# Starting the last layer's experts on 19 full tiles of thirteen batches, and dispatching the last three batches beside them

**Profile.** One profiled execution on the slowest core, in us unless ns is written; L12 is line 12 of the kernel. 1 busy time (PEld: TensorE's weight loads), 2 busy tenths in 40 slices (PEclk: granted clock), 3 DMA queues, 4 the chain that ended last, 5 costly groups with the idle time before them and its releaser, 6 DMA issues. The chain is left out here.

```text
span 1318.8 us, 29604 instructions
## 1 busy us (share of the span) xinstructions
PE 1117.2 (85%) x10133; PEld 832.0 (63%) x10133; DVE 788.3 (60%) x2314; ACT 660.1 (50%) x1416; POOL 559.9 (42%) x857
## 2 busy tenths in 40 slices
PE   2999999995799999985699985999999992399990
PEld 1555555543688888874588873555555551399990
DVE  3566666653477777764465644566777652377773
ACT  2366666654566666631334332466666651266650
POOL 3433333102665556521532303235777647155551
PEclk9999999997899999997799995799999995699995
DMA  4643344300555555540990004333333301122216
GB/s 138 211 148 128 143 126 152 115 35 17 185 188 189 188 185 186 186 151 18 352 329 3 1 1 136 114 115 122 130 130 130 130 19 33 45 72 73 73 55 201
DMA packets 96931, 163.34 MB, mean 124 GB/s; under 512 B 10616, under 2 KB 69184, under 8 KB 90320
## 3 DMA queue, kind: packets, MB, share of 16 engines
q1 hardware_dynamic: 86608, 141.60, 32.1%
q0 software_dynamic: 8672, 19.07, 5.0%
q10 hardware_dynamic: 1504, 0.79, 0.2%
HBM read 81.88 MB, written 79.00 MB: 122 GB/s over the span
## 5 line engine op out<-in xcount | busy, mean ns | idle before, releaser
L580 DVE TENSOR_REDUCE a_seg_max<-a_ring 128x6 f32<-128x768 f32 (+1 forms) x256 | 219.4, 857 | 120.8 <-PE a_ring L814 118.9
L498 ACT ACTIVATE a_probs<-a_ring 128x768 f32<-128x768 f32 (+1 forms) x256 | 183.6, 727 | 150.0 <-PE a_ring L824 149.9
L356 POOL TENSOR_TENSOR a_qk_rows<-a_qk,a_qk_rows 128x256 fp32r<-128x256 f32 x64 | 45.4, 730 | 257.0 <-ACT a_qk_rows L471 257.0
L814 PE MATMUL a_ring<-a_strips 31*128 31x256 f32 x1024 | 138.9, 349 | 5.0 <-DMA a_strips<-strip_scratch 5.0
L824 PE MATMUL a_ring<-a_strips 32*128 32x256 f32 x1024 | 130.2, 332 | 4.3 <-DMA a_strips<-a_neg_max_t 4.2
L844 PE MATMUL a_o_ps<-a_probs,a_v_aug 128*32 128x128 f32 (+2 forms) x2048 | 126.9, 320 | 0.9 <-ACT a_o_t L504 0.8
L814 PEld LDWEIGHTS a_ring<-a_strips 31*128 31x128 f32 x1024 | 82.4, 197 | 69.2 <-issue 61.9
L787 PE MATMUL a_ring<-a_mask_s,ident_bf 128*128 128x256 bf16 (+1 forms) x512 | 111.1, 301 | 1.0 <-ACT a_xt L460 1.0
L796 PE MATMUL a_ring<-a_mask_t,ident_bf 128*128 128x256 bf16 (+1 forms) x512 | 104.1, 286 | 8.2 <-DVE a_seg_max L580 5.6
L2153 POOL DMA_INDIRECT returned<-ffn_y_rows,ffn_back_index x78 | 74.8, 959 | 82.5 <-DVE ffn_y_rows L2247 70.3
L1236 POOL DMA_INDIRECT moa_q_pick<-query_rows,moa_q_index x64 | 63.4, 991 | 79.6 <-issue 71.1
(11 more groups left out here) (337 smaller groups left out, 2995.8 us busy)
## 6 DMA issues: line engine op xcount, KB each, us to landing
a_strips<-strip_scratch SPq DMA_DIRECT2D x32, 1024.0 KB, 4.9
strip_scratch<-a_qk_rows SPq DMA_DIRECT2D x96, 256.0 KB, 2.8
slots<-blank SPq DMA_DIRECT2D x8, 2210.0 KB, 20.7
query_rows<-moa_q_rows SPq DMA_DIRECT2D x32, 512.0 KB, 2.9
moa_masks<-mask_scratch SPq DMA_DIRECT2D x16, 1024.0 KB, 5.4
moa_band_in<-band_scratch SPq DMA_DIRECT2D x32, 192.0 KB, 2.6
ffn_slot_in<-slots SPq DMA_DIRECT2D x39, 130.0 KB, 2.3
band_scratch<-moa_band SPq DMA_DIRECT2D x16, 256.0 KB, 3.3
```

Of the source, the lines that this page charges most:

```text
L498: act.activation(probs[u % 2][:, lo:lo + 2, :], ring[slot_of["t", u, half]][:, :, cfg.t_at:cfg.t_at + W], ACT.Exp, scale=scale).then_inc(p ...
L580: dve.tensor_reduce(seg_max[:, lo:lo + 2, u % GROUPS, :], src, mybir.AxisListType.X, ALU.max, negate=True).then_inc(s_reduced, 1)
L814: mm = pe.matmul(s_ps[:, j, (1 - late) * SEQ:(2 - late) * SEQ], rows[:, 0, late * P:(late + 1) * P], rows[:, 1, :], start=False, stop=(lat ...
```

**Old kernel.**

| | us |
|---|---|
| median of three executions | 1322.47 |
| the profiled execution | 1320.64 |
| its span | 1318.8 |
| PE busy | 1117.2 |
| DVE busy | 788.3 |
| ACT busy | 660.1 |
| POOL busy | 559.9 |
| span start to last slot scatter begun | 1124.49 |
| mean granted TensorE clock | 0.928 |

**Reference program.**

```python
def _L1_ffn_ref(x, Ws, bs, Wg, Wu, Wd):
    logits = xt @ Ws + bs
    topk_w, topk_idx = jax.lax.top_k(logits, K)
    topk_w = jax.nn.softmax(topk_w, axis=-1)
    combine = jnp.sum(jax.nn.one_hot(topk_idx, E, dtype=xt.dtype) * topk_w[..., None], axis=1)
    g = jnp.einsum('td,edf->tef', xt, Wg)
    u = jnp.einsum('td,edf->tef', xt, Wu)
    h = jax.nn.silu(g) * u
    y = jnp.einsum('tef,efd->ted', h, Wd)
    out = jnp.einsum('ted,te->td', y, combine)
...
    x = x + _L1_attn_ref(_layernorm(x, axis=-1), L1_attn_W_attn, L1_attn_b_attn, L1_attn_W_proj, L1_attn_b_proj)
    x = x + _L1_ffn_ref(_layernorm(x, axis=-1), L1_ffn_Ws, L1_ffn_bs, L1_ffn_Wg, L1_ffn_Wu, L1_ffn_Wd)
```

**Patch.** Dispatch within the attention phase covers the first 13 batches, and the phase ends 12 steps earlier. The first list of tiles holds 19 tiles, all of them full by the counts of 13 batches. The last three batches (6 tiles of 128 rows) are normalised, routed and scattered by instructions that stand between those of the expert tiles; a second list, from the full counts, names the other 20 tiles. SyncE loads tile 19 after the late scatters. There are 31 more semaphores in `gated_experts`. Shortened to its core:

```diff
+EARLY = 13
+LATE = (BATCH - EARLY) * HALVES
+FIRST_TILES = -(-(2 * EARLY * SEQ - EX * (SPAN - 1)) // SPAN)
...
-        steps = range(-9 if dispatch is None else -10, UNITS + LEAD + (4 if dispatch is None else 17))
+        steps = range(-9 if dispatch is None else -10, UNITS + LEAD + (4 if dispatch is None else 5))
...
-            return dp is not None and 0 <= d < BATCH
+            return dp is not None and 0 <= d < EARLY
...
-                sp.wait_ge(dispatch.scattered[i], 16 * 2 * HALVES * ((BATCH - 1 - i) // ROW_SETS + 1))
+                sp.wait_ge(dispatch.scattered[i], 16 * 2 * HALVES * ((EARLY - 1 - i) // ROW_SETS + 1))
             for i in range(SLOT_TILES):
+                if i == FIRST_TILES:
+                    sp.wait_ge(s["row_at_ready"], 2)
+                    sp.wait_ge(s["late_scattered"], 16 * 2 * LATE)
                 load_slots(i)
...
+            def late_deviations():
+                pool.wait_ge(s["late_var_ready"], 1)
...
+            def late_take():
+                pool.wait_ge(s["late_picked_ready"], 1)
+                pool.tensor_tensor(late_taken[:, :, :], late_picked[:, :, 0, :], late_picked[:, :, 1, :], ALU.add).then_inc(s["late_taken_ready"], 1)
+                pool.wait_ge(s["late_gap_exp_ready"], 1)
+                pool.tensor_scalar(late_total[:, :], late_gap_exp[:, :], 1.0, None, ALU.add).then_inc(s["late_total_ready"], 1)
...
+            def late_tag():
+                pool.wait_ge(s["late_first_ready"], 1)
...
+            def late_scatter(j):
+                if j == 0:
+                    pool.wait_ge(s["late_rows_ready"], LATE // 2)
+                    pool.wait_ge(s["late_tagged"], 1)
+                    pool.wait_ge(s["late_index_ready"], 1)
+                for k in range(2):
+                    pool.indirect_dma_start(out=slots, out_offset=bass.IndirectOffsetOnAxis(ap=late_index[:, 2 * j + k:2 * j + k + 1], axis=0),
+                                            in_=late_rows[:, k, j, :], in_offset=None).then_inc(s["late_scattered"], 16)
...
+            late_deviations()
             for i in range(SLOT_TILES):
+                if i == 5:
+                    late_take()
+                if i == 7:
+                    late_tag()
+                if 8 <= i < 8 + LATE:
+                    late_scatter(i - 8)
                 send_back(i)
...
+            def late_normal(k):
+                if k == 0:
+                    act.wait_ge(s["late_shift_ready"], 1)
+                for j in (2 * k, 2 * k + 1):
+                    ins = act.activation(late_rows[:, :, j, 0:DIM], late_tile(j).unsqueeze(1).broadcast_to([P, 2, DIM]),
+                                         ACT.Identity, bias=late_shift[:, j:j + 1], scale=late_rstd[:, j:j + 1])
+                ins.then_inc(s["late_rows_ready"], 1)
+
+            def late_rows_turned(k, i):
+                act.wait_ge(s["late_turned"], k + 1)
+                act.wait_ge(s["x_turned"], i + 1)
+                act.activation(late_xt[:, k * SPAN:(k + 1) * SPAN], x_ps[:, SPAN:2 * SPAN], ACT.Copy).then_inc(s["late_xt_ready"], 1)
+
+            def late_exp():
+                act.wait_ge(s["late_gap_ready"], 1)
+                act.activation(late_gap_exp[:, :], late_gap[:, :], ACT.Exp).then_inc(s["late_gap_exp_ready"], 1)
...
+                    if 2 <= i < 2 + LATE // 2:
+                        late_rows_turned(i - 2, i + 1)
                     high_x(i + 1)
                 gates(i)
+                if i < LATE // 2:
+                    late_normal(i)
+                if i == 6:
+                    late_exp()
...
+            first, last = slice(0, FIRST_TILES), slice(FIRST_TILES, SLOT_TILES)
...
+            def count_tiles(n, counts, at):
+                dve.wait_ge(s["counted"], n)
...
+            def used_tiles():
+                dve.tensor_scalar(capped[:, :], tiles_to[:, :], float(FIRST_TILES), None, ALU.min).then_inc(s["capped_ready"], 1)
+                dve.wait_ge(s["capped_ready"], 1)
+                dve.tensor_copy(used[:, 0:1], capped[:, 0:1]).then_inc(s["used_ready"], 1)
+                dve.tensor_tensor(used[:, 1:EX], capped[:, 1:EX], capped[:, 0:EX - 1], ALU.subtract).then_inc(s["used_ready"], 1)
+                dve.tensor_scalar(first_row[:, :], capped[:, 0:1], float(SPAN), None, ALU.mult).then_inc(s["used_ready"], 1)
...
+            def late_slots():
+                dve.wait_ge(s["late_place_ready"], 1)
+                dve.tensor_tensor(late_placed[:, :, :, :], late_picked[:, :, :, :],
+                                  late_place[:, :, :].unsqueeze(2).broadcast_to([P, LATE, 2, EX]), ALU.mult).then_inc(s["late_placed_ready"], 1)
+                dve.wait_ge(s["late_placed_ready"], 1)
+                dve.tensor_reduce(late_slot[:, :], late_placed[:, :, :, :].rearrange("p n k e -> p (n k) e"), mybir.AxisListType.X,
+                                  ALU.add).then_inc(s["late_slot_ready"], 1)
+                dve.wait_ge(s["late_slot_ready"], 1)
+                dve.tensor_copy(late_index[:, :], late_slot[:, :]).then_inc(s["late_index_ready"], 1)
...
+            count_tiles(1, count_ps, full_steps)
+            tile_jumps(1)
+            tile_experts(1, first)
+            list_tiles(1, first)
+            late_norm()
+            used_tiles()
             dve.wait_ge(s["weight_at_ready"], 1)
             low_weights(0)
             low_x(0)
             for i in range(SLOT_TILES):
                 if i + 1 < SLOT_TILES:
                     low_weights(i + 1)
+                    if i in (5, 8, 10):
+                        dve.wait_ge(s["x_hi_ready"], i + 2)
+                    if i == 5:
+                        late_logits_in()
+                    if i == 8:
+                        late_places()
+                    if i == 10:
+                        count_tiles(2, late_ps[:, 0, :], steps)
                     low_x(i + 1)
                 if i > 1:
                     weighted(i - 2)
                 multiply(i)
+                if i == 5:
+                    late_best()
+                if i == 6:
+                    late_choose()
+                if i == 7:
+                    late_pick()
+                if i == 8:
+                    late_first_shares()
+                if i == 9:
+                    late_slots()
+                if i == 10:
+                    tile_jumps(2)
+                if i == 11:
+                    tile_experts(2, last)
+                if i == 12:
+                    list_tiles(2, last)
...
+                pe.wait_ge(dispatch.carried_ready, EARLY)
...
+            def late_turn(k, i):
+                pe.wait_ge(s["late_rows_ready"], k + 1)
+                after(pe, s["x_lo_ready"], i)
+                for j in range(2):
+                    mm = pe.transpose(x_ps[:, SPAN + j * P:SPAN + (j + 1) * P], late_rows[:, 0, 2 * k + j, 0:DIM], ident[:, :])
+                mm.then_inc(s["late_turned"], 1)
+
+            def late_logits_out(i):
+                pe.wait_ge(s["late_xt_ready"], LATE // 2)
+                after(pe, s["x_lo_ready"], i)
+                for j in range(LATE):
+                    mm = pe.matmul(late_ps[:, j, :], late_xt[:, j * P:(j + 1) * P], w["Ws"][:, :], start=True, stop=True,
+                                   skip_group_check=True)
+                mm.then_inc(s["late_logits_done"], 1)
+
+            def late_rank(i):
+                pe.wait_ge(s["late_taken_ready"], 1)
+                after(pe, s["x_lo_ready"], i)
+                pe.matmul(late_ps, dispatch.before[:, :], late_taken[:, :, :], start=True, stop=False, skip_group_check=True)
+                pe.matmul(late_ps, dispatch.ones[:, :], dispatch.carried[:, :].unsqueeze(1).broadcast_to([P, LATE, EX]),
+                          start=False, stop=False, skip_group_check=True)
+                for j in range(LATE - 1):
+                    mm = pe.matmul(late_ps[:, j + 1:LATE, :], dispatch.ones[:, :],
+                                   late_taken[:, j, :].unsqueeze(1).broadcast_to([P, LATE - 1 - j, EX]),
+                                   start=False, stop=(j == LATE - 2), skip_group_check=True)
+                mm.then_inc(s["late_ranked"], 1)
+
+            def late_count(i):
+                pe.wait_ge(s["late_place_ready"], 1)
+                after(pe, s["x_lo_ready"], i)
+                pe.matmul(late_ps[:, 0, :], dispatch.ones[:, :], dispatch.carried[:, :], start=True, stop=False, skip_group_check=True)
+                for j in range(LATE):
+                    mm = pe.matmul(late_ps[:, 0, :], dispatch.ones[:, :], late_taken[:, j, :], start=False, stop=(j == LATE - 1),
+                                   skip_group_check=True)
+                mm.then_inc(s["counted"], 1)
...
+                if 2 <= i < 2 + LATE // 2:
+                    late_turn(i - 2, i + 1)
+                if i == 5:
+                    late_logits_out(i + 1)
+                if i == 8:
+                    late_rank(i + 1)
+                if i == 10:
```

(156 more changed lines are left out.)

37 lines of the change are left out of this document (10 added, 27 removed).

**Forecast.** After attention the kernel was taken to wait for GpSimd's dispatch, then to be bound by TensorE. Terms: -26 + 2.5 + 1.5 + 1.5 + 6 + 1.5 = -13, so 1309.5 us from 1322.47, range 1300 to 1318.

**Outcome.** New time over old: 0.9911, so faster.

The changed kernel takes 1311.58 us (median of four executions, 1309.41 to 1316.58) beside 1322.28 us for the kernel before. The ratio is 0.9911, with a 95% interval of 0.9884 to 0.9938: about 0.9% faster.

The account below looks back on a forecast made before the run.

Parts of the forecast that it names:

- gross saving: Tail between attention and experts: twelve steps removed, 24.5 us from scatters plus about 1.5 us of dispatch work, 26 us saved.
- The new end of the attention phase: End of attention: four scatters of the thirteenth batch at 0.96 plus 0.31 us each end near 1101 instead of 1125.5.
- GpSimd's queue: Beside tiles 8 to 13: four transfers a tile, 5.1 us against 3.70, delay tile 19's rows; stall of 6 us.
- low clock behind it: After the stall for tile 19's rows: TensorE at a lower clock, 1.5 us.
- Late routing: Expert stage: TensorE's late transposes, logits and counts about 2.5 us, short stalls behind late routing about 1.5 us.
- Clearing 31 more semaphores: Given back for 31 more semaphores to clear: 1.5 us.
- The rival on the slower side: Late work blocks in-order engines, tiles 5 to 19 each losing about 2 us: 30 against 26, about 1327 us; slower 0.05.

**Why the prediction was right, and where it was off.**

I forecast 1309.5 us; the two measurements of the changed kernel gave 1311.58 and 1309.64 us. In what follows the expert stage is the time from the first expert product to the down products of the last tile but one.

**The main cause.** The experts begin earlier because GpSimd's scatters of the last three batches, with their routing, no longer stand between attention and experts. With the early start alone, the last three batches never routed, the kernel took 1296.11 us against 1323.54: 27.4 us is the gross saving, where I had put 26. The changed kernel took 1309.64 us in the same set of runs, so 13.5 us of it are given back. About half of that is one queue: with the 12 late scatters (GpSimd's transfers of the last three batches' rows, which now stand beside the expert tiles) left out the time was 1303.07 us, so they cost 6.6 us.

**The new end of the attention phase** was forecast at 1101 us. In the first profile it was 1107.3, because TensorE's clock stood at 0.50 of full speed (1.2 GHz) from 1085 us on; the same program profiled again kept 1.00 there until 1090 us, and GpSimd was done at 1100.3 us. That fall was not forecast, and a second execution of the same program did without it. In that second profile the first expert product came 1142.85 - 1116.05 = 26.8 us sooner than in the kernel before. Of this, 25.1 us are the last scatter; the other 1.7 us lie in the end of the attention block and the making of the list, which I had said would stay as they were.

**GpSimd's queue** was the larger item of the sum. The step said: four indirect transfers a tile at 1.27 us against a period of 3.70 us let the queue fall behind, so the rows of tile 19, the first that needs the late batches, come 39 us after tile 9 begins and are wanted at 33 us, a stall of 6 us and 1.5 us of low clock behind it. In the first profile tile 9 began at 1161.8 us, the first late scatter started 4.8 us later (forecast 5.5) and the last one 33.9 us into it (forecast 33.5), and the rows were turned at 1201.0, 39.2 us into it. The 28 us that I put between those two starts are 22 periods of 1.27 us where 21 lie between them, and some transfers took 1.2 to 1.7 us where I had 0.96, so it was 29.0 us; the two misses nearly cancel, which is luck. The need was mis-sized: tiles 9 to 17 were themselves slowed, so TensorE asked at 1196.1 us, 34.3 us into it, and the wait was 4.9 us; in the second profile 3.8 us. The low clock behind the wait cost 2.7 us in the first profile and 1.6 in the second, as the turn of tile 19 and the next are 6.42 and 5.27 us apart where 3.68 is the period. When the scatters went out two tiles' worth at a time beside three expert tiles instead of one beside each of six, no wait for tile 19 was left, with the same number of transfers. So its cause is the order in GpSimd's queue. The time was then 1303.11 us, 6.5 us less by the medians, of which the expert stage shows 3.4 us; waits of TensorE for VectorE, itself waiting for results to be sent, took about 1.8 us back.

**Late routing** was put at 2.5 us of TensorE work and 1.5 us of stalls, 4 us. The expert stage without the scatters was 147.5 us against 143.3 us with no late routing at all, 4.2 us, but the clock at the stage's start was higher in the first of these by some 1.1 us, so about 5.3 us is the better figure. TensorE waited 1.3 to 1.4 us for results that VectorE weighted late and 0.9 us for GpSimd's sum of the late choices, some 2.3 us of stalls, which leaves 3.0 us for its own late transposes and products. Both parts are larger than forecast.

**A low clock at the stage's start** was not in the sum. The first down products came 5.7 us behind the first product in the kernel before and 7.0 us behind it in the changed kernel, with a granted clock of 0.75 and 0.50 in the first 5 us: 1.3 us. With the early start alone it was 7.0 us too, without the scatters 5.95 us; what decides it is open.

**Clearing 31 more semaphores** was put at 1.5 us, a guess for which I had no row. From the end of the last addition to the end of the span it took 1318.8 - 1313.29 = 5.5 us before and 1314.6 - 1307.48 = 7.1 us after; with the early start alone, which has none of the new semaphores, 5.8 us. That is 1.3 to 1.6 us.

In the second profile these add up. The first product came 26.8 us sooner; given back were 3.8 us of the wait, 1.6 us of low clock behind it, 2.2 us of short stalls, 3.0 us of late work, 1.3 us of low clock at the start and 1.6 us of clearing: 13.5 us in all, which leaves 13.3, and the span is 13.4 us shorter. My sum was 26 less 13. So the mechanism was right, and the total is closer than its parts: the wait was 2.2 us too large in it, the late routing 1.2 us too small, and the low clock at the start missing.

**The rival on the slower side**, every tile from 5 to 19 losing 2 us, did not come: with the late routing in place and its scatters left out, the 39 tiles together lost the 4.2 to 5.3 us above.

The Trainium skill, Perfetto Trace Analysis, section "DMA Instruction — SWDGE (GPSIMD)", says that the profiler ends such an instruction when the last descriptor is written, not when the data have moved. The trace agrees in that the busy time ends before the landing: the last late scatter is busy 0.97 us on GpSimd and lands 2.30 us after its start. Whoever adds up GpSimd's busy time alone misses the landing.

**What to carry to other kernels.**

When work is moved beside a stage, price it in the queue of the engine that issues it, not only in the engine that bounds the stage: GpSimd was busy 31 of 60 us in the kernel before, yet four transfers a tile, 5.1 us against a period of 3.70, six times over put it some 8 us behind by that sum, and one consumer, the load of tile 19, stood at the end of it. Put the transfers that something waits for ahead of those that only need to be done in time, as far as the ring of buffers behind the others reaches: here that took away the wait of 3.8 us and its low clock, at the price of about 1.8 us of other waits. Build the ladder of kernels (gross saving, then each cost back) before reading small differences, and look where two profiles part: here the same program gave spans 9.2 us apart, 5.3 us of it from a clock that fell early.

**What was not expected.**

TensorE's granted clock can fall to 0.50 while a phase is still busy. In the stretch 1085 to 1090 us TensorE was busy 5.00 of 5.00 us in both profiles of the same program, at 0.50 with 34 matmuls in the first and at 1.00 with 60 in the second. In the 5 us before, it had been busy 4.01 us in the first, where the clock was already 0.90 on average, and 4.04 us in the second, at 1.00. Two other kernels with the same attention phase part in the same way. With the early start alone TensorE was busy 4.01 us from 1075 to 1080 us at a clock of 1.00, and had 0.50 in the next 5 us; with the scatters in pairs it was busy 4.01 us in the same stretch at 1.00, and kept 1.00. So these busy shares do not tell the executions apart, and what does is open.

ScalarE's exponential for three batches made two table loads in the middle of the expert tiles, as the timeline of the changed kernel shows:

```profile
1150.52 1.28 ACT L2267 ACT_TABLE_LOAD   x1
...
1151.81 0.21 ACT L2267 ACTIVATE ffn_late_gap_exp<-ffn_late_gap 128x6 f32<-128x6 f32 x1
...
1153.54 1.28 ACT L2284 ACT_TABLE_LOAD   x1 [0.37 <-PE ffn_last_ps L2569]
...
1154.83 0.38 ACT L2284 ACTIVATE ffn_gated<-ffn_last_ps 128x256 f32<-128x256 f32 x1
...
1156.68 0.99 POOL L2208 TENSOR_TENSOR ffn_late_taken<-ffn_late_picked 128x48 bf16<-128x48 f32 x1 [3.49 <-DVE ffn_late_picked L2403]
```

Each load is 1.28 us. The Trainium skill, ScalarE: Activation LUTs, section "What ACT_TABLE_LOAD costs", states the same 1283 ns and a drain of about 1380 ns with it. The load agrees. The drain does not show here: the exponential begins 0.01 us behind the first load, and ahead of the second ScalarE was idle 0.37 us waiting for TensorE. ScalarE had the room: none of TensorE's waits names it. The last line is GpSimd's sum of the late choices, for which TensorE waited 0.9 us; GpSimd itself waited 3.49 us for VectorE there.
